# Experts' outputs added by one-hot matmuls in PSUM, and the relative attention's position stacks made behind its first layernorm and projection

## The edit

Per expert, TensorE now adds the outputs itself. VectorE builds, for each half of an expert's 256 slots, a matrix "sent" of 128 x 2048 float32 that holds the token's weight where the slot's token is the column's, and zero elsewhere. TensorE multiplies the transposed output rows y with it, in four matmuls of 512 columns, accumulating over all experts in four PSUM banks. At the end ScalarE copies the four banks to SBUF, TensorE transposes them back, and VectorE adds them to X. The weighed bias, the indirect DMAs that add, the copy x_d and its store and reload are gone. The one-hot matrix "hot" has another layout, tile innermost, from a table slots_bf that GpSimd fills once; GpSimd also fills tokens_f. In the relative attention the stacks of positions are split after the first batch's statistics and transposed after its projection.

```diff
-        hot = sb("hot", [P, 2, TILES, P], BF16)
+        hot = sb("hot", [P, 2, P, TILES], BF16)
+        sent = sb("sent", [P, SENT, TILES * P])
...
-            nc.vector.tensor_tensor(hot[:, e % 2], iota_bf[:, None, :].to_broadcast([P, TILES, P]),
-                                    place[:, :, e:e + 1].to_broadcast([P, TILES, P]), ALU.is_equal).then_inc(S["hot"], 1)
+            nc.vector.tensor_tensor(hot[:, e % 2], slots_bf[:], place[:, e:e + 1, :].to_broadcast([P, P, TILES]), ALU.is_equal
+                                    ).then_inc(S["hot"], 1)
...
+        def dve_sent(dve, e, half):
+            i = HALVES * e + half
+            if i == 0:
+                dve.wait_ge(S["tokens_set"], 1)
+            dve.wait_ge(S["tokens"], 3 * (e + 1))
+            wait_if(dve, S["combined"], i - SENT + 1)
+            nc.vector.tensor_scalar(sent[:, i % SENT, :], tokens_f[:].rearrange("p n c -> p (n c)"), token_f[:, e, half:half + 1],
+                                    weight[:, e, half:half + 1], ALU.is_equal, ALU.mult).then_inc(S["sent"], 1)
+
+        def dve_y(dve, e):
+            dve.wait_ge(S["down"], e + 1)
+            wait_if(dve, S["combined"], HALVES * (e - 1))
+            nc.vector.tensor_tensor(y[:, e % 2], ps_y, bd[:, e:e + 1, :].to_broadcast([P, HALVES, DM]), ALU.add
+                                    ).then_inc(S["y"], 1)
...
+        def pe_combine(pe, e, half):
+            i = HALVES * e + half
+            pe.wait_ge(S["y"], e + 1)
+            pe.wait_ge(S["sent"], i + 1)
+            for q in range(CHUNKS):
+                mm = nc.tensor.matmul(ps_sum[q], y[:, e % 2, half, :], sent[:, i % SENT, q * CHUNK:(q + 1) * CHUNK], start=i == 0,
+                                      stop=i == HALVES * E - 1)
...
-                    for half in range(HALVES):
-                        nc.gpsimd.indirect_dma_start(
-                            out=x_d[:, :], out_offset=bass.IndirectOffsetOnAxis(ap=token[:, e, half:half + 1].bitcast(U32), axis=0),
-                            in_=y[:, e % 2, half, :], in_offset=None, compute_op=ALU.add).then_inc(S["added"], 16)
...
-                sp.dma_start(X[:], x_d[:, :].rearrange("(n p) c -> p n c", p=P)).then_inc(reloaded, 16)
...
                 for e in range(E):
+                    pe_expert_down(pe, e)
+                    if e > 0:
+                        pe_combine(pe, e - 1, 0)
                     if e + 1 < E:
                         pe_expert_up(pe, e + 1)
+                    if e + AHEAD < E:
+                        pe_slots(pe, e + AHEAD)
+                    if e > 0:
+                        pe_combine(pe, e - 1, 1)
                     if e + 2 < E:
                         pe_transpose_xg(pe, e + 2)
-                    pe_expert_down(pe, e)
-                    if e + AHEAD < E:
-                        pe_slots(pe, e + AHEAD)
+                pe_combine(pe, E - 1, 0)
+                pe_combine(pe, E - 1, 1)
+                for q in range(CHUNKS):
+                    pe.wait_ge(S["turned_back"], q + 1)
...
+                    for t in range(CT):
+                        mm = nc.tensor.transpose(ps_turned[q][:, t * P:(t + 1) * P],
+                                                 zT[:, q * CHUNK + t * P:q * CHUNK + (t + 1) * P], ident[:])
+                    mm.then_inc(S["x_done"], 1)
...
                 for e in range(E):
                     if e + AHEAD < E:
                         dve_hot(dve, e + AHEAD)
-                    dve_weigh(dve, e)
+                    dve_sent(dve, e, 0)
+                    dve_y(dve, e)
+                    dve_sent(dve, e, 1)
                     if e + AHEAD < E:
                         dve_tokens(dve, e + AHEAD)
+                for q in range(CHUNKS):
+                    dve.wait_ge(S["x_done"], q + 1)
+                    tiles = X[:, q * CT:(q + 1) * CT, :].rearrange("p t c -> p (t c)")
+                    nc.vector.tensor_tensor(tiles, ps_turned[q], tiles, ALU.add)
```

In the relative attention:

```diff
         def vector_program(dve):
             dve_positions(dve)
-            dve_offsets(dve)
-            dve.wait_ge(reloaded, 16)
             for g in STEPS:
...
                 for b in batch_at(g, NORM + 2):
                     dve_standardise_of(dve, b)
+                if g == NORM + 1:
+                    dve_split_positions(dve)
                 if g == NORM + 2:
+                    dve_offsets(dve)
+                if g == TURN_POS:
                     dve_posT(dve)
...
+        TURN_POS = -27
```

More of the change, by code:

```diff
@@ L612, with relative_attention @@
 LAG, LEAD = 4, 18
-def relative_attention(nc, stage, X, ident, ident_bf, constants, weights, reloaded):
+def relative_attention(nc, stage, X, ident, ident_bf, constants, weights):
     exp_scale = float(1.0 / np.sqrt(np.float32(HD)))
@@ L705, in pe_positions, with pe_turn_positions @@
                                  stop=True).then_inc(S["pos_mm"], 1)
+        def pe_turn_positions(pe):
             pe.wait_ge(S["pos3"], PER)
+            pe.wait_ge(S["qkv"], PER)
             for h in range(2):
@@ L812, in tensor_program @@
             pe_positions(pe)
-            in_t = {h: (S["posT_" + "ab"[h]], 1) for h in range(2)}
+            in_t = {}
             in_w = {}
@@ L842, in tensor_program @@
                         in_t[h] = (S["qT_" + "ab"[h]], b + 1)
+                if g == TURN_POS:
+                    in_t.clear()
+                    pe_turn_positions(pe)
+                    in_t[0], in_t[1] = (S["posT_a"], 1), (S["posT_b"], 1)
                 if is_step(g - LAG):
@@ L949, in scalar_program @@
         def scalar_program(act):
-            act.wait_ge(S["pos_tr"], 1)
-            nc.scalar.copy(half_of(posT, 0), ps_tb[0]).then_inc(S["posT_a"], 1)
             for g in STEPS:
+                if g == TURN_POS:
+                    act.wait_ge(S["pos_tr"], 1)
+                    nc.scalar.copy(half_of(posT, 0), ps_tb[0]).then_inc(S["posT_a"], 1)
                 if is_step(g - LAG):
@@ L982, in dve_positions, with dve_split_positions @@
         def dve_positions(dve):
+            dve.wait_ge(S["pos_mm"], PER)
             for it in range(PER):
-                dve.wait_ge(S["pos_mm"], PER)
                 nc.vector.tensor_tensor(posn[:, it, :], ps_x[:, it * DM:(it + 1) * DM], bp[:], ALU.add).then_inc(S["posn"], 1)
+        def dve_split_positions(dve):
+            for it in range(PER):
                 dve.wait_ge(S["posn"], it + 1)
@@ L2038, with expert_choice_ffn @@
 GATHERS = 5
-def expert_choice_ffn(nc, stage, X, ident, reloaded, args):
+SENT = 4
+def expert_choice_ffn(nc, stage, X, ident, args):
     E = EXPERTS0
@@ L2064, in expert_choice_ffn @@
         iota = sb("iota", [P, P])
-        iota_bf = sb("iota_bf", [P, P], BF16)
+        slots_bf = sb("slots_bf", [P, P, TILES], BF16)
+        tokens_f = sb("tokens_f", [P, TILES, P])
         wu = sb("wu", [P, E // 2, FF])
@@ L2069, in expert_choice_ffn @@
         bd = sb("bd", [P, E, DM])
-        weighed_bd = sb("weighed_bd", [P, 2, HALVES, DM])
         ones = sb("ones", [P, P])
@@ L2093, in expert_choice_ffn @@
         second = sb("second", [P, TILES, E])
-        place = sb("place", [P, TILES, E], BF16)
+        place = sb("place", [P, E, TILES], BF16)
         parts = sb("parts", [P, TILES, E, 5], BF16)
@@ L2097, in expert_choice_ffn @@
         rest = sb("rest", [P, TILES, E])
-        hot = sb("hot", [P, 2, TILES, P], BF16)
+        hot = sb("hot", [P, 2, P, TILES], BF16)
+        sent = sb("sent", [P, SENT, TILES * P])
         sums = sb("sums", [P, HALVES, 5])
         token = sb("token", [P, E, HALVES], I32)
+        token_f = sb("token_f", [P, E, HALVES])
         weight = sb("weight", [P, E, HALVES])
@@ L2106, in expert_choice_ffn @@
         z_d = nc.dram_tensor(f"{stage}_z", [BATCH * SEQ, DM], F32)
-        x_d = nc.dram_tensor(f"{stage}_x", [BATCH * SEQ, DM], F32)
         ps_x = [ps(f"ps_x{i}", [P, CT, P]) for i in range(2)]
         ps_l = ps("ps_l", [P, 512])
[L2110 to L2114, removed]
+        ps_u = ps("ps_u", [P, 512])
+        ps_d = ps("ps_d", [P, 512])
+        ps_up = [ps_l[:, 0:CAP], ps_l[:, CAP:2 * CAP], ps_u[:, 0:CAP]]
+        ps_y = ps_d[:, 0:HALVES * DM].rearrange("p (h c) -> p h c", c=DM)
+        ps_h = ps_d[:, HALVES * DM:HALVES * DM + HALVES * 5]
+        ps_sum = [ps_x[1][:].rearrange("p t c -> p (t c)")] + [ps(f"ps_sum{q}", [P, CHUNK])[:] for q in range(1, CHUNKS)]
+        ps_turned = [ps_x[0][:].rearrange("p t c -> p (t c)"), ps_l[:], ps_u[:], ps_d[:]]
         ps_lt = ps_l[:, 0:TILES * E].rearrange("p (n e) -> p n e", e=E)
@@ L2118, in expert_choice_ffn @@
             counted summed bits hot picked sums tokens xg_T xgT up mid down
-            weighed y added """ + " ".join(f"gather{i}" for i in range(GATHERS)))
+            slots_set tokens_set sent y combined summed_T turned_back x_done """ + " ".join(f"gather{i}" for i in range(GATHERS)))
         def wide(t):
@@ L2162, in _ @@
                 pool_rstd_all(nc, pool, S, B)
```

(73 more changed lines are left out.)

6 lines of the change are left out of this document (2 added, 4 removed).

## The program it belongs to

```python
def _L0_ffn_ref(x, Wr, br, W_up, b_up, W_down, b_down):
    ...
    k = n_tok // E                       # 2048 tokens, E = 8 experts, k = 256
    Sm = softmax(xf @ Wr + br)
    G_t, idx_t = jax.lax.top_k(Sm.T, k)  # each expert chooses its 256 tokens
    tokens = xf[idx]
    mid = silu(einsum('keh,ehf->kef', tokens, Wu) + bu)
    out = einsum('kef,efh->keh', mid, W_down) + b_down
    y = jnp.zeros_like(xf).at[idx].add(G[..., None] * out)

x = x + _L0_ffn_ref(_layernorm(x), ...)
x = x + _L0_attn_b_ref(_layernorm(x), ...)   # relative attention:
    pos = _sinusoid_pos_emb(S, D) @ Wp + bp
    pos_score = einsum('bhsp,htp->bhst', q + v, pos)
x = x + _L0_ffn_ref(_layernorm(x), ...)
```

## Where the time went without the edit

| | before |
|---|---|
| median of 3 runs | 1624.54 us |
| profiled execution, time | 1623.01 us |
| profiled execution, span | 1621.2 us |
| mean granted TensorE clock | 0.85 |
| PE busy | 1258.2 us (78%) |
| DVE busy | 1004.7 us (62%) |
| ACT busy | 691.5 us (43%) |
| POOL busy | 504.7 us (31%) |

### Profiler output for the unedited kernel

How to read it: one execution, slowest core, us unless ns; L and a number is a source line. 1 busy time by engine, 2 the same in 40 slices (tenths; PEclk the granted TensorE clock), 3 DMA queues, 4 the chain that set the end, 5 groups by cost and what they waited for, 6 DMA issues and landing times. The chain is left out here.

```text
span 1621.2 us, 28725 instructions
## 1 busy us (share of the span) xinstructions
PE 1258.2 (78%) x8808; PEld 811.7 (50%) x8808; DVE 1004.7 (62%) x3462; ACT 691.5 (43%) x1587; POOL 504.7 (31%) x730
## 2 busy tenths in 40 slices
PE   7899884362799999734429987899984788779998
PEld 5677663251355555433416653566652343356665
DVE  5877766633588887666217651676664776167676
ACT  6787870021677777301103554322221475522221
POOL 4544331272356655504624543000003330010000
PEclk9999995585699999856755997899995699889999
DMA  3000004022899999330254310000005431000001
GB/s 124 1 1 0 1 1 123 11 33 36 249 281 275 274 263 270 87 94 17 33 112 121 102 43 7 11 20 19 19 15 106 102 91 43 2 16 20 19 19 36
DMA packets 143339, 125.56 MB, mean 77 GB/s; under 512 B 12355, under 2 KB 137622, under 8 KB 143222
## 3 DMA queue, kind: packets, MB, share of 16 engines
q1 hardware_dynamic: 137590, 119.91, 27.6%
q0 software_dynamic: 5632, 4.20, 1.9%
HBM read 68.17 MB, written 54.00 MB: 75 GB/s over the span
## 5 line engine op out<-in xcount | busy, mean ns | idle before, releaser
L1590 DVE TENSOR_REDUCE a_nmax<-a_ps_n 128x2 f32<-128x512 f32 (+1 forms) x256 | 150.3, 619 | 75.1 <-PE a_ps_n L1396 42.3
L1904 ACT ACTIVATE f_act_h<-f_ps_a 128x512 f32<-128x512 f32 x136 | 81.2, 597 | 270.0 <-PE f_ps_a L1876 270.0
L1926 DVE SCALAR_TENSOR_TENSOR X<-f_ps_y,f_gate,X 128x128 f32<-128x128 f32 x544 | 153.1, 344 | 43.9 <-PE f_ps_y L1888 42.2
L1888 PEld LDWEIGHTS f_ps_y<-f_w,f_hT 128*128 128x128 f32 x1088 | 143.1, 193 | 74.3 <-issue 60.8
L1524 ACT ACTIVATE a_pT<-a_ps_w 128x512 f32<-128x512 f32 (+1 forms) x256 | 134.2, 545 | 99.0 <-PE a_ps_w L1381 97.6
L1170 POOL TENSOR_SCALAR a_sneg<-a_sneg,a_nmax 128x256 f32<-128x256 f32 x128 | 125.7, 984 | 99.1 <-DVE a_nmax L1080 99.0
L1888 PE MATMUL f_ps_y<-f_w,f_hT 128*128 128x128 f32 x1088 | 145.2, 277 | 9.9 <-DVE f_hT L1918 9.9
L1876 PE MATMUL f_ps_a<-f_zT,f_w 128*128 128x512 f32 x272 | 143.1, 609 | 0.0
L1877 PE MATMUL f_ps_b<-f_zT,f_w 128*128 128x512 f32 x272 | 141.4, 602 | 0.0
L1918 DVE TENSOR_TENSOR f_hT<-f_ps_b,f_act_h 128x512 f32<-128x512 f32 x136 | 94.1, 692 | 75.2 <-PE f_ps_b L1877 64.2
L1080 DVE CUSTOM_DVE_ANT_0 a_sneg<-a_ps_n,a_shifted 128x256 f32<-128x256 f32 x256 | 97.9, 420 | 44.9 <-PE a_ps_n L757 44.2
(11 more groups left out here) (326 smaller groups left out, 2780.2 us busy)
## 6 DMA issues: line engine op xcount, KB each, us to landing
a_scr<-a_psb SPq DMA_DIRECT2D x64, 514.0 KB, 6.1
a_shifted<-a_scr SPq DMA_DIRECT2D x64, 512.0 KB, 7.1
f_w<-in_experts SPq DMA_DIRECT2D x34, 192.0 KB, 2.4
a_stacks<-a_hi SPq DMA_DIRECT2D x32, 192.0 KB, 2.3
a_qT<-a_stacks SPq DMA_DIRECT2D x32, 192.0 KB, 3.3
a_kT<-a_stacks SPq DMA_DIRECT2D x32, 192.0 KB, 4.1
a_stacks<-a_mid SPq DMA_DIRECT2D x32, 128.0 KB, 1.9
f_wd<-in_W_down SPq DMA_DIRECT2D x4, 512.0 KB
```

The lines of the kernel that those rows point to most:

```text
L1590: nc.vector.tensor_reduce(pair_columns(nmax[:, b % 2, it, :], quad, s), scores_bank(b, n)[:, :, 0:keys_of(it)], AX.X, ALU.max, negate=True ...
L1888: mm = nc.tensor.matmul(ps_y[c % 2][:, t, :], hT[:, c % 2, t * P:(t + 1) * P], w[:, k, 2, :], start=True, stop=True)
L1926: added = nc.vector.scalar_tensor_tensor(x, ps_y[c % 2][:, t, :], gate[:, c * CT + t, bass.ds(e + k, 1)], x, ALU.mult, ALU.add)
```

## On the chip

New time over old: 1.0484, so slower.

The changed kernel takes 1703.72 us (median of four runs, 1700.28 to 1710.94), against 1625.27 us before on the same chips. The ratio is 1.0484 with a 95% interval of 1.0436 to 1.0532: 78 us slower, far outside the range of the prediction.

What follows compares the result with a forecast made beforehand. The prediction took TensorE to bind the expert loops at some 60 us; +4.5 (second stage), +7 (first stage), -9 (earlier starts), -5 (clock) gave near -2.5, so 1622 us, range 1610 to 1634.

Steps and rivals of the forecast that it cites:

- the 18 us behind the last expert's output: End of the second expert stage: last additions and reload of X, 18 of the stage's 61.1 us, were all to go.
- The copies, transposes and additions, with the change of stage: End of the expert stage: copies, transposes back and additions to X add about 3.5 us, the change of stage about 2.
- 64 float32 matmuls of 512 columns a stage, at 143.1 / 272 = 0.53 us each: Expert loops: adding the experts' outputs on TensorE was to cost up to 33 us a stage.
- TensorE would bind the loop: Expert loops: TensorE's work, projections and combining together, was to set the loop at some 60 us, VectorE just under it.
- the 65 us forecast for the second loop: Second expert stage: 65 to 66 us in total was forecast, against 61 before.
- 2.3 us for a sent matrix: VectorE in the expert loops: each sent matrix was to take about 2.3 us, with no fast mode.
- the one-hot matrix would take half of 2.28 us: VectorE ahead of the gathers: with contiguous bf16 operands, hot was to cost half its 2.2 us a piece.
- the loop would begin 4 to 5 us sooner: Start of each expert stage: four cheaper hot matrices ahead of the first gathers were to save 4 to 5 us.
- the first stage would be 7 us slower: First expert stage and relative attention's start: the reload's lost cover and moved position stacks were to cost about 7 us.
- 4.5 for the second: Second expert stage: added TensorE work against the removed tail was to make it 4.5 us slower.
- a higher clock into the attentions: Attentions after the expert stages: TensorE, busy to the stage's end, was to carry a higher clock, worth 2 to 6 us.

## Afterwards

### Why the prediction was wrong

The main cause of the 78 us: adding the experts' outputs takes TensorE about 58 us a stage (59.13 and 57.93 us busy), because a float32 matmul of 512 columns is two instructions of 0.43 us, 0.86 us in all. 64 of them a stage are 55 us at this rate. With three quarters of them left out for 14 of the 16 halves of experts in each stage, the first expert loop fell from 101.15 to 67.1 us and the kernel to 1638.4 us; with the same matmuls in bf16 it fell to 59.9 us and the kernel to 1634.1 us.

By the Trainium skill, "FP8 and Floating Point Precision", TensorE Precision Notes, true float32 takes four passes through the array. The times agree: 3.5 us against 0.86 us for the same four matmuls is a factor of four.

The prediction's steps in turn:

- It said that the 18 us behind the last expert's output would go, with the chain of indirect DMAs and the reload. The chain and the reload went: GpSimd's busy time in the first loop fell from 38.5 to 13.0 us. The stretch did not: 17.6 us still lie behind the last output of the second stage, and 13.9 of them are the combining of the last two experts. The sum had this work in its total for TensorE, at too low a price. The copies, transposes and additions, with the change of stage, were put at 3.5 + 2 us and took 3.9 behind the last combining.
- The step that failed: "64 float32 matmuls of 512 columns a stage, at 143.1 / 272 = 0.53 us each", up to 33 us. The 272 are instructions, not matmuls of the program; they fill 136 banks, as ScalarE's row for the same banks (x136) on the same page of the profile said. The cost is 2 x 0.43 = 0.86 us each by the distance of the instructions, and the term was 33 us where it measured 55 by this distance and 58 as busy time. That is 22 to 25 us a stage. The count was at fault and not the rate: 128 instructions at the row's 0.53 us would have given 67 us, more than was measured. No other term of the sum was as large, and its unit was not checked. The timeline before the change had the same check: a down projection is six matmuls in the program and twelve in its row.
- It said that TensorE would bind the loop. That was right: making VectorE's sent matrices twice left the first loop at 101.2 us. But the sum took TensorE as always fed. TensorE's new order puts the transposes of gathered rows behind the combining, ScalarE's copy of them stands ahead of the SiLU, and TensorE waited 1.55 us ahead of six of the eight down projections of each loop. With only these transposes moved ahead, the kernel took 1683.2 us, 20 less, and the two loops 11.6 and 12.4 us less. So the missed wait is the second cause. The 22 to 25 us of the matmuls and these 12 account for the 34 us between the 65 us forecast for the second loop and the 99.3 measured.
- It said 2.3 us for a sent matrix, as it read no fast mode in the standardising operation on 128 columns. Measured: 1.34 us for 2048 columns. The 0.34 us of the standardising are too short for a rate to be read: a line through the two (an estimate, from two different operations) gives 0.5 ns a column and a fixed part of 0.27 us, most of the 0.34. The error was harmless, because VectorE had slack.
- It said that the one-hot matrix would take half of 2.28 us and that the loop would begin 4 to 5 us sooner. It took 1.22 us, and the way from the first one-hot matrix to the first down projection shrank from 20.5 to 16.4 us in the first stage and from 20.0 to 15.6 in the second. The Trainium skill, "VectorE: DVE Perf Modes", Mode 2×_1P, asks for 16-bit operands with step one; the new layout has both, and the trace agrees. But the table that the layout needs is filled by GpSimd for 5.39 us beside VectorE's last standardising, four operations that took 6.04 us in place of 1.12, and in the first stage the first one-hot matrix began 4.9 us later than before (309.80 against 304.87). 3.6 us of that arise there: the standardising began 1.05 us later than before and the router's softmax behind it 4.65 us later. The gain and this cost nearly cancel.
- It said that the first stage would be 7 us slower, against 4.5 for the second, because the position stacks had hidden its reload and their splitting would now stand ahead of the first standardising, their transposes ahead of the query stacks. The move itself shortened the relative attention's start: from its first matmul to its first position scores it takes 17.2 us, and with the old order alone put back it was 18.3 us. The splitting does stand ahead of the first standardising, but all of it and the offsets stood ahead of the statistics before. What is lost, by the rows, is the cover of the reload: from X complete to the first scores the way grew from about 15.2 to 18.2 us.
- It said a higher clock into the attentions, worth 2 to 6 us. The granted clock was higher: 0.65 against 0.50 in the relative attention's start, 0.73 against 0.66 in the causal attention's first 100 us. It bought nothing that shows: from the relative attention's first layernorm to the second stage's first down projection the kernel took 371.8 us before and after, and from the causal attention's first layernorm to the end 800.1 us against 799.2.

### What to carry to other kernels

Before a rate is taken from a row, divide its count by something that the program fixes, such as the operations that read the results: a float32 matmul has two instructions in each row here, and one of 512 columns costs four times its bf16 twin. Where an engine becomes the bound of a loop, its program order becomes everybody's order: look at what each other engine must have from it before it can serve it, and give that first. And when waiting on DMAs is replaced by matmuls, compare whole turns of the loop: here before the change eight turns with their tail took 61 us, about 8 us each, and a turn with 6.9 us of extra float32 matmuls took 12.6 us.

### What the runs showed of the hardware that was not expected

```profile
326.80 0.55 PE L2306 MATMUL f_ps_h<-f_rows,f_hot 128*128 128x10 bf16 x16
```

```profile
330.61 1.10 PE L2349 MATMUL f_ps_d<-f_rows,f_hot 128*128 128x10 bf16 x16
```

Over eight experts that is some 4 us of TensorE a stage. The layout is what changed in these matmuls, but no run puts the old one back alone.

The stages behind the second loop, the same code in each kernel, took 795.4 to 808.4 us by the kernel. In the stretch from 100 to 378 us behind the causal attention's first layernorm the granted clock was 0.93 to 0.94 in the three shortest (795.4 to 800.1 us) and 0.89 to 0.91 in the four longest (804.9 to 808.4 us). The two go together; what sets either is open.
